# A later wait for VectorE's scan and a reordered second convolution stage in a two-layer image kernel

## The diff under test

In layer 1 the four waits ahead of VectorE's first pair of scans are the same, but in another order: the wait for the product (`s_m`), which VectorE itself computes, comes last. In the second convolution stage of layer 0 ScalarE makes its third copy (`out_minus(j, 2)`) ahead of the points of the next unit, and no longer waits for all banks of the unit before. GpSimd subtracts the ten rows of a unit of this stage in two instructions of 6 and 4 rows; the second waits until VectorE has summed the rows of an earlier unit (`vf`). The counts that VectorE's `form` waits for follow.

```diff
--- before.py
+++ after.py
@@ -595,7 +595,7 @@
         OUT_STEP = FORM + 4
         BANKS = 7
         vq = count("s_dve_qk_link", NJ * QK_STEP + 1)
-        s_sp = count("s_row_steps", 2 * NJ - 1)
+        s_sp = count("s_row_steps", 3 * NJ - 2)
         vf = count("s_dve_out_link", NJ * OUT_STEP)
         s_pq = count("s_qk_points", NJ)
         s_hq = count("s_qk_points_high", NJ)
@@ -1195,7 +1195,7 @@
                 def body(j, par):
                     at0 = [j * OUT_STEP + FORM]
                     if not is_last(j):
-                        form(vf, at0, j + 1, s_pf, s_lf, j + 1, n_steps=j + NJ + 1)
+                        form(vf, at0, j + 1, s_pf, s_lf, j + 1, n_steps=2 * j + NJ + 2)
                     dve.wait_ge(vf.sem, vf.at(b, at0[0]))
                     pair(0, 0, s_co, j * 3 + 1, s_fd)
                     pair(1, 1, s_co, j * 3 + 2, s_fd)
@@ -1957,10 +1957,9 @@
                 def body(j, par):
                     out_minus(j, 0)
                     out_minus(j, 1)
+                    out_minus(j, 2)
                     if not is_last(j):
-                        act.wait_ge(s_ob.sem, s_ob.at(b, j * 4))
                         points_high(s_pf, s_hf, j + 1, 1 - par)
-                    out_minus(j, 2)
 
                 act.wait_ge(s_ms.sem, s_ms.at(b, NP))
                 pair_loop(act, body)
@@ -1981,23 +1980,26 @@
 
             def image(b):
 
-                def steps(j):
-                    xrows = lambda r0, n_: xpad[:, bass.ds(j * 8 + r0, n_), :].rearrange("p r w -> p (r w)")
-                    nc.gpsimd.tensor_tensor(usual.steps[:, 0:10 * WP], xrows(2, 10), xrows(0, 10), ALU.subtract).then_inc(s_sp.sem, 1)
+                def steps(j, r0=0, n_rows=10):
+                    xrows = lambda r_, n_: xpad[:, bass.ds(j * 8 + r_, n_), :].rearrange("p r w -> p (r w)")
+                    nc.gpsimd.tensor_tensor(usual.steps[:, r0 * WP:(r0 + n_rows) * WP], xrows(r0 + 2, n_rows), xrows(r0, n_rows), ALU.subtract).then_inc(s_sp.sem, 1)
 
                 pool.wait_ge(s_of.sem, s_of.at(b, NK))
-                for done, first in ((s_pq, 1), (s_pf, 0)):
-                    if first:
-                        pool.wait_ge(s_pq.sem, s_pq.at(b, 1))
-                        steps(1)
-                    else:
-                        pool.wait_ge(s_pq.sem, s_pq.at(b, NJ))
-                        steps(0)
-                        pool.wait_ge(s_pf.sem, s_pf.at(b, 1))
-                        steps(1)
-                    with pool.Fori(2, NJ) as j:
-                        pool.wait_ge(done.sem, done.at(b, j))
-                        steps(j)
+                pool.wait_ge(s_pq.sem, s_pq.at(b, 1))
+                steps(1)
+                with pool.Fori(2, NJ) as j:
+                    pool.wait_ge(s_pq.sem, s_pq.at(b, j))
+                    steps(j)
+                pool.wait_ge(s_pq.sem, s_pq.at(b, NJ))
+                steps(0)
+                pool.wait_ge(s_pf.sem, s_pf.at(b, 1))
+                steps(1, 0, 6)
+                steps(1, 6, 4)
+                with pool.Fori(2, NJ) as j:
+                    pool.wait_ge(s_pf.sem, s_pf.at(b, j))
+                    steps(j, 0, 6)
+                    pool.wait_ge(vf.sem, vf.at(b, j * OUT_STEP - OUT_STEP + FORM))
+                    steps(j, 6, 4)
 
             with pool.Fori(0, B) as b:
                 image(b)
@@ -2517,12 +2519,11 @@
                         between()
                     return
                 g, h = gh(k)
-                dve.wait_ge(s_m.sem, s_m.at(c, k + 1))
-                dve.wait_ge(s_da.sem, s_da.at(c, k + 1))
-
                 dve.wait_ge(s_ysum.sem, s_ysum.at(c, k - 3))
                 if not fresh:
                     dve.wait_ge(s_cout.sem, s_cout.at(c, k - BL + 1))
+                dve.wait_ge(s_da.sem, s_da.at(c, k + 1))
+                dve.wait_ge(s_m.sem, s_m.at(c, k + 1))
                 first = lambda j: 0.0 if fresh else carry[:, h, 4 * g + j:4 * g + j + 1]
                 for j in range(2):
                     m = nc.vector.tensor_tensor_scan(hid[:, k % 4, j, :], da[:, k % 2, j, :], t0[:, j, :], first(j), ALU.mult, ALU.add)
```

## The computation

```python
# layer 0, the parts that the second convolution stage computes
# (its 1x1 and attention matrices are folded into one 5x5 kernel)
out_s = einsum('bhcd,bhdn->bhcn', attn_s, v_s)       # v_s: conv3 and conv5 of a 1x1 conv of x
out_s_l = concat([conv(x, c3_w, pad=1, groups=64), conv(x, c5_w, pad=2, groups=64)])
ssa = conv(concat([out_s, out_s_l]), projs_w)
x1 = x + fsa + ssa                                   # fsa: the spectral block
# layer 1, per image, 16384 pixels in a row, 256 channels d, 16 states n
def step(hs, inp):
    d_t, B_t, C_t, u_t = inp
    dA = exp(d_t[:, :, None] * A)
    h_new = dA * hs + (d_t * u_t)[:, :, None] * B_t[:, None, :]
    y_t = einsum('bdn,bn->bd', h_new, C_t)
    return h_new, y_t
```

## Baseline

| | |
|---|---|
| time, median of 3 runs | 22731.9 us (22729.21 to 22734.57) |
| profiled execution, its own time | 22739.75 us |
| its span in the trace | 22737.9 us |
| TensorE busy | 20299.5 us (89%) |
| VectorE busy | 19692.8 us (87%) |
| ScalarE busy | 13558.1 us (60%) |
| GpSimd busy | 13079.7 us (58%) |

### Profiler output for the unedited kernel

How to read it: one execution, slowest core, us unless ns; L and a number is a source line. 1 busy time by engine, 2 the same in 40 slices (tenths; PEclk the granted TensorE clock), 3 DMA queues, 4 the chain that set the end, 5 groups by cost and what they waited for, 6 DMA issues and landing times.

```text
span 22737.9 us, 318013 instructions
## 1 busy us (share of the span) xinstructions
PE 20299.5 (89%) x97601; PEld 11581.1 (51%) x97601; DVE 19692.8 (87%) x25881; ACT 13558.1 (60%) x20743; POOL 13079.7 (58%) x4861
## 2 busy tenths in 40 slices
PE   4989898999999989899899899899899899899898
PEld 3777777777777777533333333333333333333333
DVE  4767676767676767799999999999999999999999
ACT  2424242424242424377777777777777777777777
POOL 0000000000000000399999999999999999999998
PEclk7999999999999999999999999999999999999999
DMA  2131323232323231444444444444444544544544
GB/s 95 67 112 68 111 70 109 73 106 76 103 78 101 77 101 64 139 169 173 195 170 172 194 172 170 195 172 169 196 171 169 198 169 169 198 169 169 198 169 167
DMA packets 1136132, 3206.91 MB, mean 141 GB/s; under 512 B 345770, under 2 KB 617531, under 8 KB 850107
## 3 DMA queue, kind: packets, MB, share of 16 engines
q1 hardware_dynamic: 1135546, 3199.60, 38.6%
HBM read 2900.83 MB, written 298.46 MB: 141 GB/s over the span
## 4 chain that ended last, share of the span: by engine, by line
PE 35%; DVE 12%; issue 7%; DMA 2%; ACT 2%; DVEq 1%; ACTq 0%; SPq 0%; POOL 0%; POOLq 0%
PE yp L2303 17%; PE pj L2259 8%; DVE hid L2536 5%; DVE hid L2528 5%; PE pj L2318 2%; PE pj L2276 2%; PE pj L2267 2%; PE yp L2295 2%; PE pj L2288 1%; DVE delta L2572 1%; DMA img<-x 1%; DMA bc<-bc_rows 1%; ACT xn L2399 1%; DVE carry L2544 0%; ACT L2406 0%
## 5 line engine op out<-in xcount | busy, mean ns | idle before, releaser
L2637 POOL TENSOR_TENSOR hid<-hid,bc 128x2048 f32<-128x2048 f32 x2048 | 7813.8, 3815 | 673.6 <-DVE carry L2544 667.7
L2303 PE MATMUL yp<-hid,ident 128*128 128x512 f32 x16384 | 7347.3, 597 | 190.8 <-POOL hid L2637 189.6
L1986 POOL TENSOR_TENSOR work<-xpad 128x1320 f32 (+1 forms) x248 | 740.6, 2986 | 8670.7 <-DVE work L1028 4927.1
L2303 PEld LDWEIGHTS yp<-hid,ident 128*128 128x128 f32 x16384 | 3040.6, 189 | 4401.9 <-issue 3971.1
L2528 DVE TENSOR_TENSOR_SCAN hid<-da,carry,t 128x512 f32<-128x512 f32 x3968 | 4860.0, 1266 | 111.0 <-DVE carry L2544 7.9
L2536 DVE TENSOR_TENSOR_SCAN hid<-t,carry,hid 128x512 f32<-128x512 f32 x3968 | 4830.6, 1259 | 20.5 <-ACT t L2374 20.5
L1748 ACT ACTIVATE work<-bk 128x256 f32<-128x256 f32 (+2 forms) x3696 | 1625.4, 482 | 4349.8 <-PE bk L1367 4106.6
L2630 POOL TENSOR_TENSOR hid<-bc,du 128x1024 f32<-128x1024 f32 x2048 | 4100.0, 2002 | 199.5 <-PE yp L2303 163.1
L2374 ACT ACTIVATE t<-delta,v_a 128x512 f32<-128x512 f32 x4096 | 2660.6, 681 | 1664.0 <-DVE hid L2536 1660.9
L2259 PE MATMUL pj<-xn,w_x 128*128 128x512 f32 x4096 | 2293.3, 712 | 1103.8 <-ACT xn L2399 1055.0
L2385 ACT ACTIVATE t<-bc 128x1024 f32<-128x1024 f32 x2048 | 2094.6, 1023 | 1373.7 <-DVE hid L2528 1311.1
(11 more groups left out here) (314 smaller groups left out, 21574.2 us busy)
## 6 DMA issues: line engine op xcount, KB each, us to landing
bc<-bc_rows SPq DMA_DIRECT2D x1024, 2048.0 KB, 7.2
work<-in_shift_d SPq DMA_DIRECT2D x256, 512.0 KB, 4.5
work<-in_x SPq DMA_DIRECT2D x256, 256.0 KB, 3.0
work<-in_x SPq DMA_DIRECT2D x128, 512.0 KB, 5.2
xpad<-in_x SPq DMA_DIRECT2D x32, 2048.0 KB, 12.2
gated<-work SPq DMA_DIRECT2D x256, 256.0 KB, 2.4
region<-gated SPq DMA_DIRECT2D x256, 256.0 KB, 2.8
region<-heads SPq DMA_DIRECT2D x1024, 64.0 KB, 2.3
```

Source lines behind the costliest of these rows:

```text
L2303: m = nc.tensor.matmul(yp[:, h, :], ident[:, :], hid[:, k % 4, n, :], start=False, stop=(g == G - 1 and n == 3), skip_group_check=True)
L2637: nc.gpsimd.tensor_tensor(hid[:, k % 4, :, :], hid[:, k % 4, :, :], bc[:, g, 1, :, :], ALU.mult).then_inc(s_hc.sem, 1)
```

## Timing with the edit

Run time went down by 0.54%.

| | before | after |
|---|---|---|
| time, median (lowest to highest) | 22733.2 us (22729.2 to 22735.3) | 22610.6 us (22597.4 to 22617.0) |
| ratio, 95% interval | | 0.9946 (0.9933 to 0.9958) |
| span of the profiled execution | 22737.9 us | 22595.5 us |
| granted clock of TensorE, whole run | 0.957 | 0.958 |

The change makes the kernel 123 us faster. The prediction was 22513 us with a range of 22440 to 22610 us: the time lies just outside, at the slow end. Of the two gains that were forecast, one came and one did not.

A forecast was written before the change was run, and what follows sets the result against it. The prediction took VectorE to set the second layer's pace, and TensorE to be the next limit in the second convolution stage. It summed 22731.9 - 118 (scan waits) - 101 (convolution stage) = 22513 us, range 22440 to 22610.

The forecast's parts named there:

- the two gains that were forecast: Second layer's scan waits put last for the product, 118 us; second convolution stage with ScalarE's third copy first, 101 us.
- the scan's waits: Second layer: product's wait last lets sums run during the product; 0.17 us, three blocks, 256 chunks, 131 us, taken as 118.
- The convolution stage: Second convolution stage: VectorE's 1.25 us wait per unit goes, unit about 0.9 us shorter; 14 units, 8 images, 101 us.
- TensorE would be the next limit: Second convolution stage: TensorE idles 0.92 us per unit for low points, so a unit gains about 0.9 us, not 1.25.
- The split of GpSimd's subtraction: Second convolution stage: two parts keep VectorE's join clear of a meeting that stretched it to 2.36 us in the first stage.
- the dear blocks would come down to the cheap ones: First scan of blocks 0, 1, 3: gap falls from 0.30 us to the 0.13 us of blocks 5 to 7.
- a busy share of 98%: Second layer: VectorE, busy 12757.5 of 13000 us, sets the pace, so its gains should mostly shorten the time.
- The rival that the prediction named: VectorE cannot run waits past the queued reduction and GpSimd's parts block it: no gain, about 22730 us; within 0.2% 0.06.

## Afterwards

### Why the prediction was wrong

The measured gain of 123 us is made by the second convolution stage alone. With that stage alone changed, the kernel took 22606.7 us; with the order of the scan's waits alone changed, 22730.9 us; before, 22730 us. The forecast had expected over half of its gain from the scan's waits.

**The convolution stage: right in its mechanism, 101 us forecast, 124 us measured.** The forecast said that VectorE's wait of 1.25 us in each unit of eight rows, for ScalarE's third copy, would go, and that TensorE would be the next limit and leave 0.9 us of it. The wait went (16.3 us to 0.0 us in 13 units), and TensorE is now busy 235 of 235 us of the stretch. The unit fell from 18.02 to 17.01 us. The forecast term was small because it counted 0.9 us for 14 units. It is 1.01 us for 15 distances and some 1.3 us ahead of the first unit, 16.4 us for an image. That makes about 132 us by the trace, beside 124 us by the medians.

**The split of GpSimd's subtraction: right.** It was said to keep VectorE's join of the pair sums clear of a meeting. With the split the join took 0.79 us in place of 0.68. With the copy moved and the subtraction in one part, it took 1.88 us and the kernel 22704.3 us, a gain of 26 us. The Trainium skill, page "GPSIMD Engine Reference", section "1. Specifications", says that GpSimd shares its SBUF interfaces with VectorE and contends with instructions that have two SBUF inputs. The trace agrees: the join has two and was held up by 1.2 us, while the pair sums with one input in PSUM kept 0.41 us.

**The scan's waits: wrong, 118 us forecast, nothing measured.** In the second layer VectorE goes through 256 chunks of pixels, each in eight blocks. In a block it forms a product, reduces the carry and starts the scan; the gap is the time from the start of this reduction to the start of the scan. Before, three dear blocks of a chunk, whose wait counts are computed anew by register sums, had 0.30 us, and three cheap ones 0.13 us. Two steps of the forecast failed.

The first is that the dear blocks would come down to the cheap ones if the wait for the product stood last. They came down from 0.30 to 0.22 us, and the cheap ones went up from 0.13 to 0.22 us. The register sums did move ahead of the product's end, as forecast. But the built program lets the first wait of a row ride in the scan and puts the others into separate instructions. A wait that stands last in the source is such a separate one, and for the product that costs 0.10 us. With the product's wait in the scan itself all six gaps were 0.12 to 0.14 us. This step alone accounts for the missing gain: the gaps of a chunk add up to about 1.35 us, beside 1.28 us before, so the change took nothing off VectorE.

The second is that a busy share of 98% makes VectorE the engine that sets the pace. The change itself did not put it to the test, but with all six gaps at 0.13 us the kernel still took 22612.8 us, against 22610.6 us for the change. TensorE stands idle for 4 us once in a chunk, until ScalarE has normalised the new pixels, and in most chunks comes out of it at half speed: eight passes that take 3.60 us elsewhere take 5.4 to 6.3 us. In the run with the shorter gaps 130 of 216 chunks followed a start with five or more slow passes, instead of 31, and VectorE's waits for TensorE's output projection rose from 16.7 to 71.5 us. With TensorE kept busy through its idle time by four matmuls without use, the same gaps made the kernel 22438.0 us against 22582.7 us with the gaps of the change. So VectorE's gain is real, 145 us, but only with TensorE at speed.

The Trainium skill, page "TensorE: Matmul & The Clock Gate", section "HAM oscillation — how this bites in real kernels", describes matmuls that come out of each wait at the lower clock, time and again. The trace agrees for most chunks: passes are 0.43 us apart in mid-chunk and 0.85 us apart after the 4 us of idle time, a ratio of two as between 2.4 and 1.2 GHz, and the granted clock of the second layer is 0.95 to 0.96 without the extra matmuls and 0.99 to 1.00 with four of them. In 22 of the 256 chunks of the run with the shorter gaps no pass was slow.

The rival that the prediction named, that VectorE could not run its waits ahead past the queued reduction and that GpSimd's parts would block it for as long as the removed wait, is not what happened. In the changed kernel the register sums no longer show, since the blocks with them have the same gap as those without; and GpSimd's parts cost the join 0.10 us, not 1.25 us.

Open is why three orders of the scan's waits, with about 1.28, 1.35 and 0.76 us of gaps in a chunk, all came to the same mean chunk of 51.18 to 51.20 us without the extra matmuls. Chunks behind a quick start follow the gaps (51.06, 51.12 and 50.64 us), and the slow starts come more often where these are shorter (70, 31 and 130 of 216). What makes the two balance so closely the runs do not show.

### What to carry to other kernels

Read the built order of waits, not the source: look which wait rides in the instruction, and let it be the one that comes last, the engine's own product above all. Before pricing a gap of an engine that is busy 98%, look for another engine that idles for microseconds in each round, and compare its first instructions after the idle time with the same ones elsewhere. When a wait is removed from VectorE, check what it will now meet on GpSimd, and which of its instructions have two SBUF inputs.

### What the runs showed of the hardware

- A wait on VectorE's own last product costs more as a separate instruction than in the instruction that needs it: 0.22 us against 0.12 us from the reduction to the scan.
- VectorE's sequencer runs waits and register sums while an earlier instruction executes, even past a queued one: with two register sums behind the product's wait the gap was 0.30 us, and with the same sums ahead of it 0.22 us, as in blocks without sums.
- VectorE's join, with two SBUF inputs, ended 0.55 us after GpSimd's subtraction in three meetings in which it took 0.80, 1.90 and 2.36 us; alone it takes 0.68 us in all.
- Work without use can shorten a kernel: eight passes of TensorE per chunk (3.6 us) took the changed kernel from 22610.6 to 22582.7 us, and the one with the shorter gaps from 22612.8 to 22438.0 us; with sixteen passes (7.03 us) the two took 22750.5 and 22724.2 us.
